# Routed w3 products from rounded halves: six experts rounded during the attention, w3 loaded ahead of w2, buffers rearranged

## The chip, the cores and the metric

One core of one Trainium2 chip runs one program. The metric is the device time of the program in microseconds (us), read as the median of several runs. A profile is one further execution, with its own time.

## The reference, cut to what matters

A layer of a vision transformer over 32 images of 36 tokens (1152 tokens, 256 features): patch embedding, attention with 16 heads and a sigmoid in place of the softmax, layer norm, and a feed-forward layer with one shared expert and eight routed ones, of which each token takes two; then a second layer norm.

```python
h = tok(x, W, b)                                  # 768 -> 256 per token
h = layernorm(h + attention(h, sign_q, sign_k, sign_v))
scores = softmax(h @ gate_w.T); idx = top_k(scores + gate_b, 2)
h1 = silu((h @ w1[e] + b1[e]) * (h @ w3[e] + b3[e]))      # HID = 352
oe = h1 @ w2[e] + b2[e]                                   # e: each of the 8 experts
out = layernorm(h + sum_k rw_k * oe[idx_k] + shared_expert(h))
```

All of it is float32. The kernel may round an operand to TensorE's faster 32-bit kind (F32R) only if it makes up for what the rounding drops: `x = x_hi + x_lo`, `w = w_hi + w_lo`, and `x w` as the three products `x_hi w_lo + x_hi w_hi + x_lo w_hi`.

## The kernel before

The work goes through these stages, each engine with an instruction list written out by hand and semaphores between them.

**Embedding** (to about 26 us). Patches and weights are loaded in slices, rounded by ScalarE (`first_hi`), the rest is formed by VectorE (`first_lo`), and TensorE does three rounded products for each (L1191). Towards the end ScalarE begins to round w1 (`round_w1`, L660).

**Attention** (to about 66 us). 16 tiles of two images (72 tokens). Per tile TensorE does scores (L1226, L1233), transposes of the tokens (L1243) and the product with the values (L1258); ScalarE the sigmoids (L642); VectorE the signed values (L881) and the residual (L889). For every 128 tokens done, a layer norm is woven in: `z_transpose` (L1268), statistics (L895), the inverse deviation on GpSimd (L536, L539), `normalise` (L903), `h1_transpose` (L1275), the copy `keep_h1T` on ScalarE (L650) and the gate's logits (L1284). ScalarE rounds the last three experts' w1 behind the sigmoids of tiles 0 to 5. GpSimd starts this stage with two memsets, the rows of ones in `hidT` and `hsT` that add the down bias (L544, L545), then forms eight pieces of `w1_lo = w1 - w1_hi` (L561, a piece is 128x352), and then alternates between deviations, queries (L553) and the other eight pieces. SyncE loads one expert's w3 behind the odd tiles and its w2 behind the even ones (L427, L430, L432).

**Shared expert beside routing** (to about 99 us). TensorE computes the shared expert in eight of nine units of 384 tokens by up to 128 hidden features (L1387) and its down product (L1406) for six of nine token tiles. VectorE gates each unit (`shared_gate`, L1022) between the steps of the routing: softmax, ranks, slots, positions, tokens and experts of the tiles, which end in the row numbers for the gathers and in the expert numbers `eid`. Its queue is one list: shift, softmax, select, gates 0 to 8, `keep_shared` (L1028), which adds the six tiles of the shared expert and the residual into `acc`.

**Routed tiles** (to about 190 us). 22 tiles of 128 rows. 18 are pure: all rows have one expert. Four (5, 9, 13 and 17) are mixed: two halves with one expert each, whose weights are loaded from memory for the occasion (L470) or copied within SBUF (L473, L474). A step of TensorE is `up(r)`, `x_transpose(r+1)`, `hid_transpose(r-1)`, `down(r-2)`. `up` of a pure tile does the w3 product in plain float32 (L1322, one operation per half of the depth) and the w1 product as three rounded ones (L1326, L1328, L1332). Each `up` and each `down` first reads the tile's expert number from SBUF into a register of TensorE's queue (L401) and works out the weights' addresses from it.

```python
for c in range(C):
    mm(ps_lo[:, u*2+1, 0:HID], xT[...c], w3s[:, c, bass.ds(e*HID, HID)], ...)
pe.wait_ge(x_hi_ready, r + 1)          # then x_hi*w1_lo, x_hi*w1_hi
pe.wait_ge(x_lo_ready, r + 1)          # then x_lo*w1_hi, last: mm1_done
```

ScalarE in a step: `keep_xT(r+1)` (copy L747, rounding L749), `keep_hidT(r-1)` (L761, L763), `silu(r)` (L755). VectorE: two bias additions per product (`gate`, L994; four in a mixed tile, L989), the rest `x_lo` of the next tile (L977), the gated product (L1004), `keep_y(r-2)` (L1011). GpSimd gathers rows (L581) and scatters the results (L589). In the first steps ScalarE also makes twelve diagonal matrices of routing weights (`diagonals`, L777).

**End.** Six token tiles are summed by TensorE from `acc` or `resid`, the shared expert and the two routed rows with the diagonals (L1521, L1414, L1526), three by VectorE (L1152); then the second layer norm and four stores.

## Time and profile before

| | us |
|---|---|
| median of 3 runs | 215.1 (214.59 to 215.34) |
| the profiled execution | 215.0 |
| its span, first to last instruction | 213.3 |

| engine | busy us | share of the span | instructions |
|---|---|---|---|
| TensorE, products (PE) | 199.1 | 93% | 1819 |
| TensorE, weight loads (PEld) | 151.4 | 71% | 1819 |
| VectorE (DVE) | 124.0 | 58% | 369 |
| ScalarE (ACT) | 102.3 | 48% | 229 |
| GpSimd (POOL) | 86.7 | 41% | 126 |

The execution's own time is 1.7 us more than its span, for what lies around it. TensorE's granted clock is 0.994 of 2.4 GHz in the mean. Products are pipelined, so their durations overlap; what a product costs is read from the distance between the starts of neighbours. A plain float32 product is two instructions in the profile, a rounded one is one. `issue` marks idle time for which the profile shows no wait; instructions of a queue itself (registers, semaphores) carry a q behind the engine.

### The profile page before, as it was taken

The page shows a single profiled execution, that of the slowest core. Times are in us where ns is not written, and L with a number is a line of the kernel's source. Part 1 is how long each engine was busy: PE and PEld are TensorE (multiplying, and loading weights), DVE is VectorE, ACT ScalarE, POOL GpSimd, SP SyncE. Part 2 cuts the span into 40 slices and gives each one's busy share as a digit, 9 for nine tenths or more (in the row PEclk, how much of TensorE's full clock was granted, in tenths as well). Part 3 has the DMA queues.
Part 4 walks back from the last instruction along what each step waited for, and adds up shares of the span by engine and source line. Part 5 has one row for each costly group of instructions (what it writes and reads, how often), then busy time and mean ns, then how long its engine had stood idle before and what let it go on. Part 6 is the DMA issues. An engine that isn't in the chain of part 4 may idle for free.

```text
span 213.3 us, 5421 instructions
## 1 busy us (share of the span) xinstructions
PE 199.1 (93%) x1819; PEld 151.4 (71%) x1819; DVE 124.0 (58%) x369; ACT 102.3 (48%) x229; POOL 86.7 (41%) x126
## 2 busy tenths in 40 slices
PE   7998997998999999899899999999999999999970
PEld 7998965776776556677588687687686687886750
DVE  1899434455445979953746555564574476441672
ACT  5866698775573172223648344443444354322032
POOL 7800099559563000043135453444355442331062
PEclk9999999999999999999999999999999999999997
DMA  6999826454456892011912363363273412011945
GB/s 210 349 369 370 291 68 196 144 151 137 138 151 214 231 354 91 0 52 32 286 54 77 106 222 126 92 236 117 88 258 77 133 56 54 25 51 57 319 165 175
DMA packets 24597, 33.70 MB, mean 158 GB/s; under 512 B 2198, under 2 KB 21243, under 8 KB 24571
## 3 DMA queue, kind: packets, MB, share of 16 engines
q1 hardware_dynamic: 22460, 27.60, 39.8%
q0 software_dynamic: 2112, 5.77, 8.4%
q8 instruction: 16, 0.26, 0.5%
q14 instruction: 9, 0.07, 0.1%
HBM read 26.67 MB, written 5.24 MB: 150 GB/s over the span
## 4 chain that ended last, share of the span: by engine, by line
PE 63%; DVE 12%; issue 10%; POOL 9%; DMA 3%; ACT 1%; SPq 0%; DVEq 0%; POOLq 0%
PE ps_hi L1358 11%; PE ps_lo L1322 11%; PE ps_lo L1309 5%; PE ps_hi L1341 3%; POOL w_lo L561 3%; PE ps_lo L1387 3%; PE ps_lo L1332 3%; PE ps_lo L1328 3%; PE ps_lo L1326 3%; PE ps_hi L1258 3%; PE ps_hi L1406 3%; PE ps_hi L1360 3%; PE ps_lo L1233 3%; PE ps_hi L1296 2%; PE ps_hi L1243 2%
## 5 line engine op out<-in xcount | busy, mean ns | idle before, releaser
L581 POOL DMA_INDIRECT xg<-h_rows,idx x22 | 21.5, 976 | 55.2 <-PE ps_hi L1296 30.6
L994 DVE TENSOR_TENSOR work<-ps_lo,scratch 128x352 f32<-128x352 f32 (+1 forms) x44 | 21.1, 518 | 27.9 <-PE ps_lo L1332 27.3
L589 POOL DMA_INDIRECT y_rows<-yb,dest x22 | 21.7, 986 | 26.9 <-DVE yb L1011 26.9
L1358 PE MATMUL ps_hi<-w2s,hidT 128*128 (+1 forms) x108 | 26.2, 379 | 0.0
L1322 PE MATMUL ps_lo<-w3s,xT 128*128 x72 | 24.8, 467 | 1.0 <-issue 1.0
L1387 PE MATMUL ps_lo<-h1T,sw 128*128 128x384 f32 (+1 forms) x72 | 25.5, 493 | 0.3 <-DVE work L1022 0.3
L642 ACT ACTIVATE scratch<-ps_lo 36x576 f32<-36x576 f32 x32 | 20.6, 644 | 9.8 <-PE ps_lo L1233 9.3
L747 ACT ACTIVATE xT<-ps_hi 128x256 f32<-128x256 f32 x22 | 8.4, 383 | 33.3 <-PE ps_hi L1296 33.3
L1358 PEld LDWEIGHTS ps_hi<-w2s,hidT 128*128 128x128 f32 (+1 forms) x108 | 19.3, 190 | 2.0
L755 ACT ACTIVATE work<-work 128x352 f32<-128x352 f32 x22 | 10.9, 497 | 15.8 <-DVE work L1004 15.8
L1387 PEld LDWEIGHTS ps_lo<-h1T,sw 128*128 128x128 f32 (+1 forms) x72 | 12.4, 181 | 8.4 <-issue 3.0
L1322 PEld LDWEIGHTS ps_lo<-w3s,xT 128*128 128x128 f32 x72 | 13.0, 189 | 7.4 <-issue 2.9
L1326 PE MATMUL ps_lo<-w_lo,x_hi 128*128 x36 | 16.4, 456 | 0.0
L561 POOL TENSOR_TENSOR w_lo<-w1s,w_hi 128x352 fp32r<-128x352 f32 x16 | 14.5, 943 | 0.1
L881 DVE TENSOR_TENSOR scratch<-ps_hi,small_t 128x128 f32<-128x128 f32 x32 | 7.7, 282 | 10.5 <-PE ps_hi L1243 10.5
L711 ACT ACTIVATE work<-ps_lo,small_t 128x384 f32<-128x384 f32 (+1 forms) x9 | 5.2, 578 | 16.6 <-PE ps_lo L1387 16.6
L1004 DVE TENSOR_TENSOR work<-work 128x352 f32<-128x352 f32 x22 | 11.4, 518 | 0.3
L1328 PE MATMUL ps_lo<-w_hi,x_hi 128*128 x36 | 11.5, 321 | 0.0
L1258 PE MATMUL ps_hi<-scratch 128*32 128x72 f32 x512 | 11.4, 229 | 0.2
L1011 DVE COPY yb<-ps_hi 128x256 f32<-128x256 f32 x22 | 9.2, 419 | 3.6 <-PE ps_hi L1358 3.4
L895 DVE BATCH_NORM_STATS2 stats<-ps_hi 128x6 f32<-128x256 f32 x9 | 3.9, 432 | 12.0 <-PE ps_hi L1268 12.0
L1341 PE MATMUL ps_hi<-ident,work 128*128 128x128 f32 (+1 forms) x66 | 10.8, 272 | 0.0
(207 smaller groups left out, 450.0 us busy)
## 6 DMA issues: line engine op xcount, KB each, us to landing
w1s<-in_w SPq DMA_DIRECT2D x8, 352.0 KB, 8.3
w3s<-in_w SPq DMA_DIRECT2D x8, 352.0 KB
scratch<-in_b SPq DMA_DIRECT2D x2, 1408.0 KB, 9.2
resid<-in_w SPq DMA_DIRECT2D x8, 352.0 KB, 3.5
yg<-y_rows SPq DMA_DIRECT2D x9, 256.0 KB, 4.7
w2s<-in_w SPq DMA_DIRECT2D x8, 256.0 KB
wp<-in_wp_T SPq DMA_DIRECT2D x4, 432.0 KB, 6.6
wp<-in_wp_T SPq DMA_DIRECT2D x6, 272.0 KB, 4.3
```

The costliest lines, as they stand in the source:

```text
L561: nc.gpsimd.tensor_tensor(w1_lo[:, at], w1s[:, at], w1_hi[:, at], ALU.subtract).then_inc(w1_lo_ready, 1)
L581: nc.gpsimd.indirect_dma_start(out=xg[:, r % 2, :], out_offset=None, in_=h1_dram, in_offset=bass.IndirectOffsetOnAxis(ap=idx[:, SLOT[r]:SL ...
L589: nc.gpsimd.indirect_dma_start(out=y_dram, out_offset=bass.IndirectOffsetOnAxis(ap=dest[:, SLOT[r]:SLOT[r] + 1], axis=0), in_=yb[:, r % 2, ...
L642: nc.scalar.activation(att[u][keys, :, queries].rearrange("k (p x) q -> k p x q", p=PAIRS), ps_lo[keys, PAIRS * u:PAIRS * (u + 1), 0:C * H ...
L994: v.tensor_tensor(dst[rows, :], ps_lo[rows, u * 2 + i, 0:HID], b13[rows, bass.ds(e * H2 + i * HID, HID)], ALU.add).then_inc(done, 1)
L1258: last = mm(ps_hi[32 * g:32 * g + 32, 0, c * TT:(c + 1) * TT], vt[u][:, h * 32:(h + 1) * 32], att[u][:, (p * C + c) * HPP + a, :], start=( ...
L1322: mm(ps_lo[:, u * 2 + 1, 0:HID], xT[:, u, c * P:(c + 1) * P], w3s[:, c, bass.ds(e * HID, HID)], start=(c == 0), stop=(c == C - 1))
L1326: mm(ps_lo[:, u * 2, 0:HID], x_hi[:, u, c * P:(c + 1) * P], w1_lo[:, bass.ds(e * C * HID + c * HID, HID)], start=(c == 0), stop=False)
L1328: mm(ps_lo[:, u * 2, 0:HID], x_hi[:, u, c * P:(c + 1) * P], w1_hi[:, bass.ds(e * C * HID + c * HID, HID)], start=False, stop=False)
L1341: last = nc.tensor.transpose(ps_hi[0:m, 1, j * P:(j + 1) * P], hid[:, u, s:s + m], ident[:, :])
L1358: last = mm(routed_y_bank(r), hidT[0:m, u, j, :], own, start=start, stop=stop)
L1387: last = mm(ps_lo[0:rows, 2 * u + j, 0:GT], sw13[:, c, at:at + rows], h1T[:, c, g * GT:(g + 1) * GT], start=(c == 0), stop=(c == C - 1))
```

## The change

- The routed w3 product of a pure tile becomes three rounded products like the one of w1, and the two are interleaved, so `up` issues twelve rounded products: eight with x_hi, then four with x_lo. It waits for x_hi ahead of its first product.
- ScalarE rounds w3 (`round_w3`): 12 pieces (six experts) behind the sigmoids of tiles 4 to 15, four in the shared expert's stage. VectorE forms `w3_lo` in place of w3 (`rest_of_w3`), one stage later: 11 pieces inside the tiles 5 to 15, piece 11 behind the last statistics, 12 and 13 behind gate 5, 14 ahead of `keep_shared(1)`, 15 behind gate 7.
- SyncE loads the eight w3 behind tiles 0 to 7 and the eight w2 behind tiles 8 to 15.
- The mixed tiles load the own half's w3 from memory too: four loads instead of three.
- Homes: `acc` is gone, sums are formed in `resid`. The six shared sums are stored to memory (`shared_dram`), since the mixed weights use that part of `resid`, and loaded back behind tile 17's up product. `hsT` moves into `scratch`, `pair_a`/`pair_b`/`at_pos` and the other routing arrays out of it, `yg`, `x_hi`, `x_lo`, `xg` and `wp` move as well.
- GpSimd's memset of `hsT` moves behind the last deviation, the one of `hidT` behind gather 1. The diagonals move from the first steps to the last two, three tiles' worth behind each, and are waited for only ahead of the last products.

```diff
             for e in range(E):
-                sp.wait_ge(av_done, 2 * e + 1)
-                load_up(w3s[:, :, e * HID:(e + 1) * HID], w3[e], weights_loaded)
-                sp.wait_ge(av_done, 2 * e + 2)
+                sp.wait_ge(av_done, e + 1)
+                load_up(w3s[:, e * C * HID:(e + 1) * C * HID].rearrange("p (c n) -> p c n", c=C), w3[e], w3_loaded[e])
+            for e in range(E):
+                sp.wait_ge(av_done, E + e + 1)
                 load_down(e, w2[e], weights_loaded)
...
+            for t in range(SF):
+                sp.wait_ge(y_ready, t + 1)
+                sp.dma_start(shared_dram[t * P:(t + 1) * P, :], resid[:, t, :]).then_inc(shared_stored, 16)
...
-                    sp.wait_ge(h1_stored, 16 * NT)
-                    sp.wait_ge(y_ready, SF)
+                    sp.wait_ge(shared_stored, 16 * SF)
                     sp.wait_ge(sup_done, UNITS - 1)
-                for at, w, x in ((mix_w1[:, 0], w1, own), (mix_w1[:, 1], w1, e), (mix_w3, w3, e)):
+                for at, w, x in ((mix_w1[:, 0], w1, own), (mix_w1[:, 1], w1, e), (mix_w3[0], w3, own), (mix_w3[1], w3, e)):
...
+            sp.wait_ge(mm1_done, MIX_POS[-1] + 1)
+            sp.dma_start(resid[:, 0:SF, :], shared_dram.rearrange("(t p) d -> p t d", p=P)).then_inc(shared_back, 16)
...
-            link(nc.gpsimd.memset(hidT[TAIL:TAIL + 1, :, NHC - 1, :], 1.0))
-            nc.gpsimd.memset(hsT[TAIL:TAIL + 1, :, NHC - 1, :], 1.0).then_inc(ones_ready, 1)
-            pool.wait_ge(ones_ready, 1)
...
+            pool.wait_ge(rstd_ready, NT)
+            pool.wait_ge(av_done, NA)
+            nc.gpsimd.memset(hsT[TAIL:TAIL + 1, :, NHC - 1, :], 1.0).then_inc(ones_ready, 1)
+            pool.wait_ge(ones_ready, 1)
...
+                if r == 1:
+                    nc.gpsimd.memset(hidT[TAIL:TAIL + 1, :, NHC - 1, :], 1.0).then_inc(hid_ones_ready, 1)
...
+            def round_w3(i):
+                act.wait_ge(w3_loaded[i // C], 16)
+                at = slice(i * HID, (i + 1) * HID)
+                nc.scalar.activation(w3_hi[:, at], w3s[:, at], ACT.Copy).then_inc(w3_hi_ready, 1)
...
+                if W3_TILE <= t < W3_TILE + C * W3_EARLY:
+                    round_w3(t - W3_TILE)
...
+                if C * W3_EARLY + i - 3 < C * E:
+                    round_w3(C * W3_EARLY + i - 3)
...
             def diagonals(j):
                 act.wait_ge(rw_ready, 1)
+                act.wait_ge(mm1_done, MIX_POS[-1] + 1)
...
             silu(0, 0)
-            diagonals(0)
             keep_hidT(0, 0)
             silu(1, 1)
-            diagonals(1)
             for r in range(2, LOOP0):
                 step(r, r % 2)
-                diagonals(r)
-            for j in range(LOOP0, len(SUMMED)):
-                diagonals(j)
...
             for r in range(LOOP1, R):
                 step(r, r % 2)
+                for j in range((r - LOOP1) * 3, (r - LOOP1 + 1) * 3):
+                    diagonals(j)
             keep_hidT(R - 1, (R - 1) % 2)
...
+            def rest_of_w3(i):
+                at = slice(i * HID, (i + 1) * HID)
+                dve.wait_ge(w3_hi_ready, i + 1)
+                v.tensor_tensor(w3_lo[:, at], w3s[:, at], w3_hi[:, at], ALU.subtract).then_inc(w3_lo_ready, 1)
...
+                if W3_TILE < t <= W3_TILE + C * W3_EARLY:
+                    rest_of_w3(t - W3_TILE - 1)
...
             statistics(NT - 1)
+            for i in range(NA - W3_TILE - 1, C * W3_EARLY):
+                rest_of_w3(i)
...
             def keep_shared(t):
                 dve.wait_ge(mm2_done, t + 1)
-                v.tensor_tensor(acc[:, t, :], y_bank(t), resid[:, t, :], ALU.add).then_inc(y_ready, 1)
+                if t == 0:
+                    dve.wait_ge(h1_stored, 16 * NT)
+                v.tensor_tensor(resid[:, t, :], y_bank(t), resid[:, t, :], ALU.add).then_inc(y_ready, 1)
...
             shared_gate(5)
+            rest_of_w3(12)
+            rest_of_w3(13)
             weigh()
             keep_shared(0)
             find_tokens()
             shared_gate(6)
             find_experts()
+            rest_of_w3(14)
             keep_shared(1)
             keep_shared(2)
             shared_gate(7)
+            rest_of_w3(15)
...
-                for c in range(C):
-                    mm(ps_lo[:, u * 2 + 1, 0:HID], xT[:, u, c * P:(c + 1) * P],
-                       w3s[:, c, bass.ds(e * HID, HID)], start=(c == 0), stop=(c == C - 1))
-                pe.wait_ge(x_hi_ready, r + 1)
+                pe.wait_ge(x_hi_ready, r + 1)
+                pairs = ((0, w1_hi, w1_lo), (1, w3_hi, w3_lo))
+                for c in range(C):
+                    for bank, hi, lo in pairs:
+                        at = bass.ds(e * C * HID + c * HID, HID)
+                        mm(ps_lo[:, u * 2 + bank, 0:HID], x_hi[:, u, c * P:(c + 1) * P], lo[:, at],
+                           start=(c == 0), stop=False)
+                        mm(ps_lo[:, u * 2 + bank, 0:HID], x_hi[:, u, c * P:(c + 1) * P], hi[:, at],
+                           start=False, stop=False)
                 pe.wait_ge(x_lo_ready, r + 1)
                 for c in range(C):
-                    last = mm(ps_lo[:, u * 2, 0:HID], x_lo[:, u, c * P:(c + 1) * P],
-                              w1_hi[:, bass.ds(e * C * HID + c * HID, HID)], start=False, stop=(c == C - 1))
+                    for bank, hi, lo in pairs:
+                        last = mm(ps_lo[:, u * 2 + bank, 0:HID], x_lo[:, u, c * P:(c + 1) * P],
+                                  hi[:, bass.ds(e * C * HID + c * HID, HID)], start=False, stop=(c == C - 1))
                 last.then_inc(mm1_done, 1)
```

## Rows read from the trace of the kernel before

**Rows 1.** The page's chain of waits, shares of the span by engine.

```profile
PE 63%; DVE 12%; issue 10%; POOL 9%; DMA 3%; ACT 1%; SPq 0%; DVEq 0%; POOLq 0%
```

**Rows 2.** Stages: length, then busy us (instructions) of each engine, clock, DMA.

```profile
36.00:66.00 30.00, 28.95 (x684) 21.07 (x685) 14.03 (x56) 19.22 (x33) 19.80 (x26) 1.00 0.51 148
66.60:90.10 23.50, 22.07 (x110) 13.67 (x108) 20.47 (x79) 9.11 (x18) 0.74 (x2) 1.00 0.56 187
101.00:189.50 88.50, 87.50 (x489) 66.41 (x489) 50.83 (x120) 39.70 (x116) 36.40 (x38) 1.00 0.38 123
```

**Rows 3.** Timeline of a pure tile: start, duration, engine, line, operation [idle before].

```profile
141.62 0.42 ACT L749 ACTIVATE x_hi<-xT 128x256 fp32r<-128x256 f32 x1
142.42 1.00 PEld L1322 LDWEIGHTS ps_lo<-w3s,xT 128*128 128x128 f32 x4
142.63 1.35 PE L1322 MATMUL ps_lo<-w3s,xT 128*128 x4
143.98 0.32 PE L1328 MATMUL ps_lo<-w_hi,x_hi 128*128 x1
144.78 0.38 PE L1296 MATMUL ps_hi<-ident,xg 128*128 128x128 f32 x2
```

**Rows 4.** Behind a mixed tile; two lines of TensorE's queue (ns min/median/max).

```profile
139.82 0.50 ACT L755 ACTIVATE work<-work 128x352 f32<-128x352 f32 x1 [1.34 <-DVE work L1004]
141.23 0.19 PEld L1358 LDWEIGHTS ps_hi<-w2s,hidT 128*128 128x128 f32 x1
...
L401 PEldq TENSOR_LOAD <-eid x44: 299/307/1027, 97.7 to 189.3; - x44
...
L1326 PEldq FUSED_REGOPS  x36: 46/53/60, 99.0 to 184.3; - x36
```

**Rows 5.** Timeline of ScalarE and TensorE in attention tile 5.

```profile
39.05 0.50 ACT L660 ACTIVATE w_hi<-w1s 128x352 fp32r<-128x352 f32 x1
39.57 0.38 ACT L650 ACTIVATE h1T<-ps_hi 128x256 f32<-128x256 f32 x1
40.16 0.61 PE L1284 MATMUL ps_hi<-small_t,h1T 128*128 128x8 f32 x4
```

**Rows 6.** VectorE's line L1004, two SBUF operands: ns min/median/max.

```profile
L1004 DVE TENSOR_TENSOR work<-work x22: 509/519/526, 102.5 to 188.1; 128x352 f32<-128x352 f32 x22
```

**Rows 7.** Timeline of GpSimd's start and what waits for it.

```profile
26.41 0.31 POOL L544 MEMSET hidT<- 1x256 f32 x1 [16.66 <-PE ps_hi L1191]
...
27.48 7.18 POOL L561 TENSOR_TENSOR w_lo<-w1s,w_hi 128x352 fp32r<-128x352 f32 x8
...
34.35 0.49 DVE L881 TENSOR_TENSOR scratch<-ps_hi,small_t 128x128 f32<-128x128 f32 x2 [0.66 <-PE ps_hi L1243]
...
36.10 0.44 PE L1275 MATMUL ps_hi<-ident,resid 128*128 128x128 f32 x2 [1.14 <-DVE resid L903]
```

**Rows 8.** Line L581, the gathers: time from issue to landing.

```profile
DMA to landing us min/median/max: 2.7/3.4/6.0
```

**Rows 9.** Timeline of VectorE's list and TensorE's waits for it.

```profile
67.72 0.22 DVE L939 TENSOR_REDUCE lmax<-ps_hi 128x7 f32<-128x56 f32 x1 [0.22 <-PE ps_hi L1284]
...
70.09 0.44 PE L1275 MATMUL ps_hi<-ident,resid 128*128 128x128 f32 x2 [0.27 <-DVE resid L903]
...
88.46 0.60 DVE L1022 SCALAR_TENSOR_TENSOR work<-ps_lo,small_t,work 96x384 f32<-96x384 f32 x1
...
90.09 1.54 PE L1406 MATMUL ps_hi<-w2s,hsT 128*128 128x256 f32 x6 [0.71 <-DVE acc L1028]
```

**Rows 10.** Timeline: six diagonals, and the last tile's copy and down product.

```profile
114.05 1.85 ACT L777 ACTIVATE diag<-ident,rw 128x128 f32<-128x128 f32 x6
...
188.66 0.50 ACT L755 ACTIVATE work<-work 128x352 f32<-128x352 f32 x1 [0.84 <-DVE work L1004]
...
190.20 0.38 ACT L761 ACTIVATE hidT<-ps_hi 128x256 f32<-128x256 f32 x1 [1.04 <-PE ps_hi L1341]
...
191.09 0.41 PEld L1358 LDWEIGHTS ps_hi<-w2s,hidT 128*128 128x128 f32 x2
```

More of the change, by code:

```diff
@@ L97, in vit_layer @@
         zT = h1T
+        with ExitStack() as late:
+            x_lo = late.enter_context(nc.sbuf_tensor("x_lo", [P, 2, C * P], F32R))
         lex = sb("lex", [P, NT, E])
@@ L106, in vit_layer @@
         work = sb("work", [P, 6 * HID])
+        w3_hi = sb("w3_hi", [P, WN], F32R)
+        with ExitStack() as late:
+            yg = late.enter_context(nc.sbuf_tensor("yg", [P, NT, TOP, D], F32))
+        w1_hi = sb("w1_hi", [P, WN], F32R)
+        POS = 2 * NT * E * E
+        with ExitStack() as early:
+            pos_space = early.enter_context(nc.sbuf_tensor("pos_space", [P, POS], F32))
         hidT = sb("hidT", [P, 2, NHC, P])
         yb = sb("yb", [P, 2, D])
+        with ExitStack() as early:
+            id_space = early.enter_context(nc.sbuf_tensor("id_space", [P, (NT - len(MIXED)) * TOP * P], F32))
         diag = sb("diag", [P, NT - len(MIXED), TOP, P])
+        x_hi = sb("x_hi", [P, 2, C * P], F32R)
+        xg = sb("xg", [P, 2, D])
+        sb("rest_of_hT", [P, HTN - 2 * NHC * P - 2 * D - (NT - len(MIXED)) * TOP * P - 2 * C * P - 2 * D])
         ident = sb("ident", [P, P])
@@ L149, in vit_layer @@
         sel_qk = sb("sel_qk", [P, C, HPP])
-        WN = E * C * HID
         sw13 = sb("sw13", [P, C, H2])
-        w3s = sb("w3s", [P, C, E * HID])
+        with ExitStack() as early:
+            w3s = early.enter_context(nc.sbuf_tensor("w3s", [P, WN], F32))
+        w3_lo = sb("w3_lo", [P, WN], F32R)
         with ExitStack() as early:
@@ L157, in vit_layer @@
         w2s = sb("w2s", [P, NHC, NE * D])
-        HTN = C * TOK // IMG * PL
-        with ExitStack() as early:
-            hT_all = early.enter_context(nc.sbuf_tensor("hT_all", [P, HTN], F32))
+        patch = wp[:, :, D:WP]
         hT = hT_all[:, :].rearrange("p (c t) -> p c t", c=C)
         hT_images = hT_all[:, :].rearrange("p (c i s) -> p c i s", c=C, s=PL)
-        acc = sb("acc", [P, NT, D])
-        x_hi = sb("x_hi", [P, 2, C * P], F32R)
-        x_lo = sb("x_lo", [P, 2, C * P], F32R)
-        sb("rest_of_hT", [P, HTN - NT * D - 4 * C * P])
-        WP = D + TOK
-        with ExitStack() as early:
-            wp = early.enter_context(nc.sbuf_tensor("wp", [P, KC, WP], F32))
-        with ExitStack() as late:
-            yg = late.enter_context(nc.sbuf_tensor("yg", [P, NT, TOP, D], F32))
-        w1_hi = sb("w1_hi", [P, WN], F32R)
-        xg = sb("xg", [P, 2, D])
-        hsT = sb("hsT", [P, 2, NHC, GT])
-        patch = wp[:, :, D:WP]
         QN = C * HPP * CH
@@ L274, in vit_layer @@
         weights_loaded = sem("weights_loaded")
+        w3_loaded = [sem(f"w3_loaded{e}") for e in range(E)]
+        w3_hi_ready = sem("w3_hi_ready")
+        w3_lo_ready = sem("w3_lo_ready")
+        hid_ones_ready = sem("hid_ones_ready")
+        shared_stored = sem("shared_stored")
+        shared_back = sem("shared_back")
         ones_ready = sem("ones_ready")
@@ L1148, in combine @@
                 dve.wait_ge(yg_loaded[t], 16)
-                dve.wait_ge(y_ready, t + 1)
+                dve.wait_ge(shared_back, 16)
                 dve.wait_ge(rw_ready, 1)
                 for k, done in enumerate((mix0_ready, mix_ready)):
-                    v.scalar_tensor_tensor(out=acc[:, t, :], in0=yg[:, t, k, :], scalar=rw[:, k, t:t + 1],
-                                           in1=acc[:, t, :], op0=ALU.mult, op1=ALU.add).then_inc(done, 1)
+                    v.scalar_tensor_tensor(out=resid[:, t, :], in0=yg[:, t, k, :], scalar=rw[:, k, t:t + 1],
+                                           in1=resid[:, t, :], op0=ALU.mult, op1=ALU.add).then_inc(done, 1)
                     dve.wait_ge(done, MIXED.index(t) + 1)
@@ L1313, in up @@
                 if mixed is not None:
-                    pe.wait_ge(mix_up_loaded, mixed * 12)
+                    pe.wait_ge(mix_up_loaded, mixed * 16)
                     for c in range(C):
-                        halves(u * 2 + 1, c, w3s[:, c, bass.ds(e * HID, HID)], mix_w3[:, c, :])
+                        halves(u * 2 + 1, c, mix_w3[0][:, c, :], mix_w3[1][:, c, :])
                     for c in range(C):
@@ L1519, in begin_sum @@
                 if t < SF:
-                    pe.wait_ge(y_ready, t + 1)
-                mm(sum_of(t), ident[:, :], acc[:, t, :] if t < SF else resid[:, t, :], start=True, stop=False)
+                    pe.wait_ge(shared_back, 16)
+                mm(sum_of(t), ident[:, :], resid[:, t, :], start=True, stop=False)
             def end_sum(t):
```

48 lines of the change are left out of this document (31 added, 17 removed).

## The prediction

> **What bounds the kernel now.** I read the chain of waits first. It gives TensorE 63%, VectorE 12%, "issue" 10% and GpSimd 9% [rows 1]: mostly a TensorE kernel, with stretches that belong to somebody else. The table by stage separates them [rows 2]. From 36 to 66 us (attention) TensorE is busy 28.95 of 30.00 us, VectorE 14.03 and GpSimd 19.80. From 66.6 to 90.1 us (shared expert beside routing) VectorE is busy 20.47 of 23.50 us, and it carries the routing arithmetic as one dependent list, so whatever is put into its queue here is time. From 101 to 189.5 us (the 22 routed tiles) TensorE is busy 87.50 of 88.50 us; the missing microsecond goes with one slow read of an expert number by its queue, 1.03 us instead of 0.31 [rows 4]. Time can be won by shortening TensorE in the third stretch, and lost by lengthening VectorE in the second.
>
> **The routed products.** One pure tile [rows 3]: its w3 product starts at 142.63 us, the second of its six rounded w1 products at 143.98, the next transpose at 144.78. Five products in 0.80 us make 0.16 us each, so all six take 0.96, and the unrounded w3 product took 2.15 - 0.96 = 1.19 us. The new w3 product is three rounded products for each of two depth halves, of the same shape: 0.96 us. Gain 0.23 us per pure tile; the four mixed tiles (5, 9, 13, 17) keep unrounded products and gain nothing. There are 18 pure tiles.
>
> Four of them, the ones behind a mixed tile, get nothing either. There the SiLU runs 139.82 to 140.32 us and the load for the down product that comes behind it starts at 141.23, 0.91 us later [rows 4]. That distance is TensorE's queue: it waits for the SiLU before the transposes, and behind that reads the expert number (TENSOR_LOAD, 0.31 us) and works out addresses before it can issue the down product. The SiLU there follows the mixed tile's four bias additions and not the tile that gets shorter, so 0.23 us won ahead of it is waited away. So 14 x 0.23 = 3.22 us is gained. Of that I take back 0.2 us at tiles 0 and 1, where the SiLU of tile 0 is as late as the products that it is needed behind; bounds 0 and 0.46 (two tiles' gain).
>
> **What the products now wait for.** Until now the w3 product needed only xT and hid both halves' making. Now the first product needs x_hi: it is ready at 142.04 us (141.62 + 0.42) and TensorE's load for that tile starts at 142.42 [rows 3]. 0.38 us is left, and it doesn't shrink with the shorter product, since both ends are counted from the previous x transpose. x_lo is needed behind eight products, 1.26 us into the tile, and is hidden. TensorE's queue gets two more register operations per tile (eight instead of six, 0.05 us each, [rows 4]) and one more semaphore instruction, which I take at the same 0.05. Where the queue is just in time, behind the four mixed tiles, the semaphore instruction stands ahead of the first product: 4 x 0.05 = 0.2 us. Bounds: 0, and all three in all 18 tiles, 2.7 us.
>
> **Rounding in attention.** ScalarE gets 12 roundings of 128x352 behind the sigmoids of tiles 4 to 15, 0.50 us each like the w1 rounding at 39.05 [rows 5]. It is busy 19.22 of 30 us there [rows 2], and most fall into gaps. One doesn't: in tile 5 the w1 rounding (39.05), the new w3 rounding and the copy of h1T (39.57 to 39.95) stand in one row, and TensorE's logits start at 40.16. The copy ends 0.50 later, at 40.45: +0.35 us with the semaphore. Bounds 0 and 0.5. VectorE gets 11 subtractions of two SBUF operands at 0.52 us (as its product of the same shape, [rows 6]) behind the residuals; with 16 us idle there I count them as hidden. If they are not, TensorE loses at most what lies in the tiles with the shortest gaps, 4 x 0.5 = 2 us.
>
> At this place a page speaks against the change. The row first: GpSimd's w1 subtractions take 7.18 us for eight, 0.90 each [rows 7], in a stretch in which VectorE's operands come from PSUM. The Trainium skill, GPSIMD Engine Reference, Key points, says that GpSimd shares its SBUF interfaces with VectorE and contends with instructions that have two SBUF inputs, as the new subtractions are. No row of the kernel before has the two together, so I keep it as a rival below.
>
> **GpSimd's start.** The two memsets of the rows of ones (26.41 to 27.48 us) are the first things in the chain that ends in TensorE's longest stall of the attention: memsets, eight subtractions, the deviation, the normalisation, the transpose at 36.10 behind 1.14 us of idle [rows 7]. They go to later places, where nobody waits (behind the last deviation, and behind gather 1). The subtractions start 1.07 us earlier, but VectorE does the next tile's values up to 34.84 before it normalises, so the transpose comes at 35.44: -0.66 us. Bounds 0 and 1.07. h1T being late in tile 5 (+0.35) stands behind it, so the two add.
>
> **Loads.** w3 comes one expert per tile and w2 behind it: the same bytes in 16 tiles, and the last weight load is still the one of w2 behind tile 15. The store of the six shared rows and its way back, and the fourth weight load per mixed tile, are new. The first mixed loads go out behind the stores, later by the landing of one, and are needed four tiles of 4 us on; gathers take 2.7 to 6.0 us to land [rows 8] and have two tiles, some 7 us. The reload of 0.75 MB can start when tile 17's products are done and is needed at the end of tile 21. I count all of it at 0; without that cover a gather that lands 1.5 us later than the worst one seen stalls one tile by about 0.5 us. The slow read of 1.03 us [rows 4] falls while the first mixed loads are in flight. The loads move, so it can vanish or meet another read: 0, bounds -1 and +1.
>
> **VectorE between attention and the tiles.** Two subtractions stand ahead of the first shift: piece 10 before the last statistics, piece 11 behind them. The shift starts at 67.72 us with 0.22 idle ahead of it [rows 9]; 2 x 0.52 less the idle and the overlap with the statistics' tail leaves +0.64 us. It reaches TensorE through the last normalisation, whose transpose is already waited for at 70.09. Pieces 12 and 13 stand between the gate that starts at 88.46 and the first shared sum, for which TensorE idles 0.71 us up to 90.09 [rows 9]: 2 x 0.52 = +1.04 us, whole. Pieces 14 and 15 come where TensorE has a shared product to do: 0. Bounds of the three: 0 (if the idle of 3 us in this stretch takes them) and 6 x 0.52 = 3.1 us.
>
> **The end.** The twelve scaled diagonals (six take 1.85 us, [rows 10]) move from the first tiles to the last two. The first six fit ahead of tile 20's copy, which waits for its transposes. The last six stand between the SiLU of tile 21 (ends 189.16) and its hidden copy (190.20): the copy starts at 191.05, and TensorE's last down product, loaded at 191.09, follows at 191.65. Behind it hang the last scatter and the reload of all rows: +0.55 us. Bounds 0 and 0.83.
>
> **Sum.** -3.22 + 0.2 + 0.2 + 0.35 - 0.66 + 0.64 + 1.04 + 0.55 = -0.90 us. The profiled execution took 215.0 us (span 213.3), the median of the runs is 215.1 (214.59 to 215.34). Forecast 215.0 - 0.9 = 214.1 us.
>
> **The rivals.** (B) VectorE's pieces cost nothing: they slide into waits that the changed order makes anyway. For it: 3 us idle in the stretch; against it: the idle is in pieces of 0.2 to 0.7 us and the chain of waits runs over VectorE. Then -0.90 - 0.64 - 1.04: 212.4 us.
> (C) The tiles don't get shorter, because TensorE's queue or x_hi sets their pace. Twelve products with dynamic operands at 0.16 us are issued where four long passes of 0.30 us (1.19 over four) used to give the queue time. It decides from the point at which x_hi plus issue takes over 0.38 us. Behind a mixed tile it is so already; against it in the other tiles is that six such products ran at 0.16 us without a gap. Then the 3.22 and the 0.2 of tiles 0 and 1 fall away: -0.90 + 3.02 = +2.1, 217.1 us, slower.
> (D) In part: either x_hi comes 0.07 us late in each of 14 tiles (1.0 us), or GpSimd's deviations are held up by subtractions with two SBUF inputs. Four of them stand ahead of a transpose that TensorE waits for, 0.3 us each, 1.2 us. Then 215.1 to 215.3 us. By the page named above the second is what happens; the first needs no page.
>
> **Chances.** Forecast 0.43, B 0.20, C 0.13, D 0.24. Two runs of this kernel can be told apart from about 0.3%, 0.65 us. Faster: three quarters of the forecast, B: 0.52. Same: a fifth of the forecast and most of D: 0.30. Slower: C and the tails of the others: 0.18. The range 212.0 to 216.6 holds B and D whole and leaves out most of C.
>
> **What would show it.** In a pure tile the distance from the first up product to the next x transpose should be 1.92 instead of 2.15 us, without idle of TensorE ahead of it (if idle: C). The tile behind a mixed one should keep its length. The transpose that stood at 36.10 should stand near 35.44. Routing should end (the first gather) about 1.4 us later; if it is not later, B. GpSimd's w1 subtractions should stay at 0.94 us; if longer, D. The last down product should stand behind the diagonals. The prediction is wrong in its core if pure tiles gain less than 0.15 us, or if routing loses over 2.5 us.

## The result and the profile after

The kernel after took 214.15 us (median of 6 runs, 213.85 to 214.43), the kernel before beside it 215.1 (6 runs, 214.59 to 215.34): ratio 0.995, 95% interval 0.9934 to 0.9966. A second measurement gave 214.0 against 215.33, ratio 0.9945 (0.9928 to 0.9962). The profiled execution took 214.26 us, its span 212.5.

The page of the kernel after, busy time and the shares of its chain of waits by engine:

```profile
PE 197.4 (93%) x1855; PEld 155.3 (73%) x1855; DVE 133.4 (63%) x385; ACT 109.2 (51%) x245; POOL 88.4 (42%) x126
...
PE 62%; DVE 16%; ACT 7%; DMA 6%; issue 4%; POOL 1%; SPq 1%; DVEq 0%; ACTq 0%
```

Against [rows 1], VectorE and ScalarE have grown in the chain (12 to 16%, 1 to 7%), GpSimd has shrunk (9 to 1%). The stages of [rows 2], here at the places that they have now (length, busy us and count of PE, PEld, DVE, ACT, POOL, clock, DMA share, GB/s):

```profile
36.00:66.00 30.00, 28.61 (x683) 20.59 (x682) 20.41 (x64) 25.11 (x46) 20.36 (x24) 1.00 0.53 150
67.40:91.70 24.30, 21.81 (x108) 13.47 (x106) 21.74 (x82) 10.66 (x22) 1.47 (x3) 1.00 0.53 179
102.50:188.50 86.00, 85.02 (x523) 69.96 (x523) 51.08 (x120) 38.30 (x112) 36.50 (x39) 1.00 0.48 153
```

The middle stage is longer (VectorE's pieces), the tiles are 2.5 us shorter, and in attention ScalarE is busy 25.11 of 30 us instead of 19.22. Timelines of the kernel after, at the places of [rows 7], [rows 5] and [rows 9] (start, duration, engine, line, operation, idle before and what ended it):

```profile
26.93 7.17 POOL L583 TENSOR_TENSOR w_lo<-w1s,w_hi 128x352 fp32r<-128x352 f32 x8 [17.18 <-PE ps_hi L1243]
35.80 0.44 PE L1327 MATMUL ps_hi<-ident,resid 128*128 128x128 f32 x2 [0.35 <-DVE resid L940]
...
39.13 0.48 ACT L693 ACTIVATE w_hi<-w3s 128x352 fp32r<-128x352 f32 x1
39.64 0.38 ACT L678 ACTIVATE h1T<-ps_hi 128x256 f32<-128x256 f32 x1
40.17 0.58 PE L1336 MATMUL ps_hi<-small_t,h1T 128*128 128x8 f32 x4 [0.25 <-ACT h1T L678]
...
47.74 0.50 ACT L693 ACTIVATE w_hi<-w3s 128x352 fp32r<-128x352 f32 x1
48.26 0.38 ACT L678 ACTIVATE h1T<-ps_hi 128x256 f32<-128x256 f32 x1
48.79 0.41 PE L1320 MATMUL ps_hi<-ident,h1T 128*128 128x128 f32 x2 [0.20 <-ACT h1T L678]
...
89.76 0.95 DVE L947 TENSOR_TENSOR w_lo<-w3s,w_hi 128x352 fp32r<-128x352 f32 x2
91.18 0.41 DVE L1076 TENSOR_TENSOR resid<-ps_hi,resid 128x256 f32<-128x256 f32 x1
91.74 0.45 PE L1461 MATMUL ps_hi<-w2s,scratch 128*128 128x256 f32 x1 [1.59 <-DVE resid L1076]
```

Read each line for the idle time in its brackets. The first transpose of an h1 tile (L1327) waits 0.35 us instead of 1.14. Two rounding operations (L693) now stand directly ahead of a copy of h1T that TensorE waits for. The third shared sum makes TensorE wait 1.59 us instead of 0.71.

Step by step, by the starts of the same operations in both profiles (after minus before, each step being what is added since the step above it):

| up to | operation, before and after | step |
|---|---|---|
| end of embedding | first scores 26.28, 26.77 | +0.49 |
| GpSimd's start | first h1 transpose 36.10, 35.80 | -0.79 |
| tile 5 | second h1 transpose 40.63, 40.61 | +0.28 |
| tile 9 | fifth z transpose 48.45, 48.79 | +0.36 |
| end of attention | eighth z transpose 64.30, 64.85 | +0.21 |
| pieces 10, 11 | last h1 transpose 70.09, 70.87 | +0.23 |
| pieces 12, 13 | third shared down product 90.09, 91.74 | +0.87 |
| routed tiles | last hidden transpose 189.68, 188.63 | -2.70 |
| last diagonals | last down product 192.38, 191.61 | +0.28 |
| the end | last instruction of the compute engines 210.00, 209.27 | +0.04 |

### The profile page after: what moved, and what is told of

Same layout as the page of the kernel before. It is cut to its first block, busy times and chain, and to the rows that moved or that the text cites. A ratio compares the mean times of both kernels' runs of the same rounds, so it can differ in the third digit from the quotient of the medians.

```text
span 212.5 us, 5578 instructions
## 1 busy us (share of the span) xinstructions
PE 197.4 (93%) x1855; PEld 155.3 (73%) x1855; DVE 133.4 (63%) x385; ACT 109.2 (51%) x245; POOL 88.4 (42%) x126
## 4 chain that ended last, share of the span: by engine, by line
PE 62%; DVE 16%; ACT 7%; DMA 6%; issue 4%; POOL 1%; SPq 1%; DVEq 0%; ACTq 0%
PE ps_hi L1413 12%; PE ps_lo L1378 6%; PE ps_lo L1385 5%; PE ps_lo L1380 5%; PE ps_lo L1361 5%; PE ps_hi L1243 5%; ACT scratch L670 4%; PE ps_hi L1394 3%; PE ps_hi L1461 3%; PE ps_hi L1415 3%; PE ps_lo L1442 3%; DMA wp<-in_wp_T 3%; PE ps_hi L1348 2%; PE ps_lo L1285 2%; DMA yg<-y_rows 2%
## 5 line engine op out<-in xcount | busy, mean ns | idle before, releaser
L1413 PE MATMUL ps_hi<-w2s,hidT 128*128 (+1 forms) x108 | 26.7, 385 | 0.5 <-issue 0.5
L1378 PE MATMUL ps_lo<-w_lo,x_hi 128*128 x72 | 25.7, 359 | 0.5 <-issue 0.5
L1380 PE MATMUL ps_lo<-w_hi,x_hi 128*128 x72 | 23.1, 323 | 0.0
L583 POOL TENSOR_TENSOR w_lo<-w1s,w_hi 128x352 fp32r<-128x352 f32 x16 | 15.1, 978 | 17.2 <-PE ps_hi L1243 17.2
L1413 PEld LDWEIGHTS ps_hi<-w2s,hidT 128*128 128x128 f32 (+1 forms) x108 | 19.2, 190 | 3.9 <-issue 1.9
L1378 PEld LDWEIGHTS ps_lo<-w_lo,x_hi 128*128 128x128 f32 x72 | 13.5, 187 | 3.1 <-issue 2.5
L1385 PE MATMUL ps_lo<-w_hi,x_lo 128*128 x72 | 14.5, 323 | 0.0
L1380 PEld LDWEIGHTS ps_lo<-w_hi,x_hi 128*128 128x128 f32 x72 | 13.6, 189 | 0.2
L1385 PEld LDWEIGHTS ps_lo<-w_hi,x_lo 128*128 128x128 f32 x72 | 12.1, 188 | 0.0
```

What stands on the lines that cost most here:

```text
L583: nc.gpsimd.tensor_tensor(w1_lo[:, at], w1s[:, at], w1_hi[:, at], ALU.subtract).then_inc(w1_lo_ready, 1)
L1378: mm(ps_lo[:, u * 2 + bank, 0:HID], x_hi[:, u, c * P:(c + 1) * P], lo[:, at], start=(c == 0), stop=False)
L1380: mm(ps_lo[:, u * 2 + bank, 0:HID], x_hi[:, u, c * P:(c + 1) * P], hi[:, at], start=False, stop=False)
L1385: last = mm(ps_lo[:, u * 2 + bank, 0:HID], x_lo[:, u, c * P:(c + 1) * P], hi[:, bass.ds(e * C * HID + c * HID, HID)], start=False, stop=(c ...
L1413: last = mm(routed_y_bank(r), hidT[0:m, u, j, :], own, start=start, stop=stop)
```

## The experiments

"Path" is the distance from the first scores to the last down product in the profile; it leaves out the embedding and the end. "Slow read" is the longest read of an expert number by TensorE's queue in the steps of tiles 1 and 2 (the usual one takes 0.31 us). Ratios are to the kernel before, run beside each.

| kernel | median us (runs) | ratio, 95% interval | first scores | path | slow read |
|---|---|---|---|---|---|
| before | 215.1 (6) | | 26.28 | 166.11 | 1.03 |
| before again | 214.12 (1) | | 26.07 | 166.01 | 0.84 |
| after | 214.15 (6) | 0.9950, 0.9934 to 0.9966 | 26.77 | 164.84 | 1.02 |
| after again | 214.0 (6) | 0.9945, 0.9928 to 0.9962 | 26.71 | 164.29 | 0.61 |
| w3 product plain | 217.26 (6) | 1.0103, 1.0070 to 1.0136 | 26.82 | 167.14 | 0.56 |
| memsets, 2.06 us | 216.73 (12) | 1.0061, 1.0036 to 1.0086 | 26.06 | 168.10 | 1.28 |
| memsets, 1.15 us | 214.62 (12) | 0.9964, 0.9943 to 0.9985 | 26.71 | 165.55 | 1.02 |
| no subtractions for w3 | 212.69 (6) | 0.9878, 0.9855 to 0.9901 | 26.11 | 164.30 | 0.80 |
| pieces 10 to 15 on GpSimd | 216.26 (7) | 1.0064, 1.0034 to 1.0093 | 26.18 | 166.93 | 0.93 |
| h1T copied first | 213.5 (10) | 0.9930, 0.9909 to 0.9951 | 26.57 | 164.00 | 1.12 |
| last diagonals late | 213.71 (7) | 0.9926, 0.9899 to 0.9953 | 26.73 | 164.50 | 0.98 |
| expert number early | 212.24 (5) | 0.9859, 0.9838 to 0.9879 | 26.61 | 163.19 | none |
| pieces 10 to 13 later | 212.63 (6) | 0.9871, 0.9841 to 0.9900 | 26.35 | 163.95 | 1.11 |
| the last three and the copy | 210.83 (6) | 0.9787, 0.9752 to 0.9822 | 26.54 | 161.21 | none |

The median of the kernel before lies between 215.1 and 215.5 us in the four sets of runs, and the slow read moves the path by up to 0.8. So single terms below are read from the step between neighbouring operations, against the second profile of the kernel after, and the medians serve as the check on the sum.

**The kernel before again.**

> The kernel before, profiled a second time. Question: is the embedding of the kernel after really 0.49 us longer (its second slice of products starts at 9.60 instead of 9.16 us, the first scores at 26.90 instead of 26.41 us), or does it differ from one execution to the next by that much? If it is scatter, the first scores here lie anywhere in 26.4 to 26.9 us and the span in 213.3 +- 0.5 us. If it is a cost of the rearranged buffers or stage, they are at 26.4 again, within 0.1 us. Also: does the slow read of an expert number, 1.03 us instead of 0.31, stand at the same tile (107 us) again, or elsewhere?

The first scores stand at 26.07. In the twelve profiles of the kernel after and its variants, which all have the same embedding, they stand between 26.06 and 26.82. The 0.49 us of the table is inside this scatter of 0.76 us. The means differ by 0.34 us (26.17 of the two profiles before, 26.51 of the twelve); whether any of that is the change's stays open. The span, 212.4 us, is 0.4 below what was expected; 0.45 of the 0.9 against the first profile lies between the last down product and the first end sum. The slow read is the same one as in the first profile, of tile 2's up product.

**The w3 product plain again.**

```
-  pairs = ((0, w1_hi, w1_lo), (1, w3_hi, w3_lo))   # six products each
+  mm(ps_lo[:, u*2+1, 0:HID], xT[...c], w3_lo as F32, ...)   # ahead of the wait for x_hi
```

> The kernel after, but the w3 product of the 18 pure tiles is one plain float32 product from xT again, ahead of the wait for x_hi, as in the kernel before; the roundings, subtractions, loads and homes of the change stay (its weights are w3's small remainder, so this part of the result is changed). Theory of the forecast: 14 of 18 pure tiles lose 0.21 to 0.23 us, and the extra semaphore instruction behind the mixed tiles goes: +2.6 to +3.0 us against the kernel after (214.15), so 216.8 to 217.2 us. Rival, all 18 tiles gain from the change: +4.1 us, 218.3. Rival, the gain of the tiles is small and came from elsewhere: under +1.5 us.

The path is 167.14 instead of 164.29, +2.85 us, with slow reads of nearly equal length (0.56 and 0.61). The median is 3.26 us higher, just above the 3.0 that the theory allowed. The profile has another 0.75 us between the last down product and the first end sum (9.39 instead of 8.64), a stretch that took 7.98 to 9.39 us in the fourteen profiles and that the edit doesn't touch; that this is the rest of the 3.26 is argued, not shown. The rounded w3 product is worth 2.85 us, 14 x 0.23 less the 0.4 that the forecast took off (2.82), and not the 4.1 of all 18 tiles.

**Memsets in front of GpSimd's start**, in two sizes.

```
+  nc.gpsimd.memset(work[TAIL:TAIL+1, 0:2*P], 1.0)      # 256 numbers, waited for
+  nc.gpsimd.memset(work[TAIL:TAIL+1, 2*P:...], 1.0)    # waited for
```

> The kernel after with two memsets of one row (256 and 764 numbers), written to an unused place, ahead of GpSimd's first w1 subtraction, where the kernel before had its two; the ones the kernel needs stay at their new places. Theory: GpSimd's start moves by 1.07 us and the transpose of the first h1 tile by 0.7 to 0.8 us: +0.75 us against the kernel after, 214.9 us. Rival, the 0.79 us seen at that transpose came from another cause (the first deviations, or the earlier end of the embedding): +0.2 us or less.

The second memset was larger than the expectation says: 1856 numbers and 1.64 us, so GpSimd began 2.06 us later against the first scores. By the end of the routing it had lost 2.99 us, of which 1.80 at the first h1 transpose and 2.98 at the second. The windows of that kernel, in three-microsecond stretches, show where the rest is from:

```profile
34.00:37.00 3.00, 0.85 (x34) 0.67 (x34) 1.19 (x4) 2.59 (x5) 2.92 (x5) 0.97 0.79 198
37.00:40.00 3.00, 3.00 (x30) 1.75 (x34) 0.07 (x2) 0.94 (x2) 1.34 (x1) 0.50 0.17 58
40.00:43.00 3.00, 3.00 (x91) 2.38 (x92) 2.25 (x10) 2.90 (x7) 1.95 (x3) 0.96 0.36 90
```

TensorE does next to nothing for 2.15 us (0.85 us busy of three), and in the next stretch its granted clock is 0.50, that is 1.2 GHz: 30 products in three microseconds where the following stretch has 91. The 1.19 us lost behind the first transpose fall in this stretch. In two of the twelve runs the clock's mean was 0.991 instead of 0.979 to 0.988, and these took 215.7 us, a microsecond less than the median.

> The kernel after with two memsets in front of GpSimd's first w1 subtraction again, now of the sizes that the kernel before had there (one row of 256 and of 768 numbers); in the run before this one the second had 1856 numbers and took 1.64 us, GpSimd started 2.06 us later, TensorE waited 2.15 us for the first h1 transpose, and its granted clock stood at 0.50 for the three us behind that. Theory: start 1.07 us later, transpose 0.79 us later against the first scores, TensorE's wait 1.1 us and its clock stays at 1.00, so +0.8 us against the kernel after. Rival (the clock falls after any such wait that is followed by the h1 transpose): +1.5 us or more.

With the old sizes GpSimd starts 1.15 us later against the first scores and the first h1 transpose comes 0.89 us later; TensorE waits 1.25 us for it and its clock stays at 1.00. Timeline, then windows:

```profile
36.63 0.44 PE L1332 MATMUL ps_hi<-ident,resid 128*128 128x128 f32 x2 [1.25 <-DVE resid L945]
```

```profile
35.00:38.00 3.00, 1.75 (x49) 1.18 (x40) 0.99 (x4) 2.30 (x6) 2.92 (x4) 1.00 0.76 218
38.00:41.00 3.00, 3.00 (x93) 2.21 (x91) 1.95 (x8) 2.93 (x6) 1.59 (x4) 1.00 0.28 68
```

Of the 0.89 us, 0.26 are gone by the second h1 transpose and 0.63 stay to the end of the routing; the median is 0.62 us higher. So moving the memsets is worth some 0.6 us, and the late copy in tile 5 costs its quarter of a microsecond only since TensorE no longer waits before it: the two don't add.

**No subtractions for w3.**

```
-  rest_of_w3(...)             # all sixteen
-  pairs = (..., (1, w3_hi, w3_lo))
+  pairs = (..., (1, w3_hi, w3_hi))
```

> The kernel after without VectorE's 16 subtractions for w3; the tiles' product x_hi w3_lo reads w3_hi a second time, so TensorE's work is the same (the remainder of w3 is left out of the result). Theory: pieces 10 and 11 cost 0.23 us, pieces 12 and 13 0.87, the others nothing: -1.1 us against the kernel after, 213.05 us. Rival, the subtractions in attention cost too, since two of them are stretched to 1.46 and 1.61 us beside GpSimd's 2.1 us operations, and GpSimd's w1 pieces 13 to 15 to 1.29: -1.6 to -2.0 us. Rival, the waits in the routing swallow what is taken out: 0 to -0.3 us.

Against the second profile of the kernel after, attention gives nothing back: -0.60 at the first scores, -0.58 at the second h1 transpose. The last h1 transpose gains 0.22 us and the third shared down product 0.87. The path hides that, since TensorE once stopped in the products with the values (L1302, 0.45 us of "issue") and lost 0.76 us there; no other profile has this. From there to the end of attention the distance stays within 0.02 us. The median is 1.3 us lower, 0.9878 against 0.9945. Pieces 10 to 13 cost 1.1 us, the twelve others nothing.

**Pieces 10 to 15 on GpSimd.**

```
+  for i in range(10, C*E):    # behind GpSimd's memset
+      pool.wait_ge(w3_hi_ready, i+1)
+      nc.gpsimd.tensor_tensor(w3_lo[:, at], w3s[:, at], w3_hi[:, at], ALU.subtract)
-  rest_of_w3(10) ... rest_of_w3(15)   # on VectorE
   round_w3: the last four two at a time
```

> The kernel after with w3's pieces 10 to 15 subtracted by GpSimd behind its memset at the end of the attention, instead of by VectorE in the routing; ScalarE rounds the last two experts two pieces at a time. Theory (each subtraction in VectorE's one list there is time, GpSimd is idle there): -0.23 - 0.87 = -1.1 us against the kernel after. Rival (contention: GpSimd's subtractions of 0.93 us each, with two operands in SBUF, hold up VectorE's routing steps beside them, as its 2.1 us operation stretched one of VectorE's from 0.52 to 1.46): two to four steps longer by 0.5 us, 0 to +1 us net.

It became 2.3 us slower: the rival's mechanism, at more than twice its size. Five of VectorE's routing steps and GpSimd's pieces, in the timeline of this kernel:

```profile
70.45 0.99 DVE L1007 TENSOR_TENSOR pos_space<-biased 128x448 f32<-128x448 f32 x1
71.36 1.34 DVE L1008 TENSOR_TENSOR pos_space<-biased 128x448 f32<-128x448 f32 x1
...
80.92 0.95 DVE L1091 TENSOR_SCALAR room<-count_i 128x8 int32<-128x8 int32 x1
83.70 0.89 DVE L1105 TENSOR_TENSOR id_space<-id_space,jump 128x72 f32<-128x72 f32 x1
84.62 0.85 DVE L1107 TENSOR_TENSOR place<-place,id_space 128x72 f32<-128x72 f32 x1
...
70.02 2.20 POOL L603 TENSOR_TENSOR w_lo<-w3s,w_hi 128x352 fp32r<-128x352 f32 x2
80.04 1.81 POOL L603 TENSOR_TENSOR w_lo<-w3s,w_hi 128x352 fp32r<-128x352 f32 x2 [7.82 <-ACT w_hi L698]
83.57 1.82 POOL L603 TENSOR_TENSOR w_lo<-w3s,w_hi 128x352 fp32r<-128x352 f32 x2 [1.72 <-ACT w_hi L698]
```

The same steps in the second profile of the kernel after:

```profile
71.19 0.61 DVE L1003 TENSOR_TENSOR pos_space<-biased 128x448 f32<-128x448 f32 x1
71.72 0.62 DVE L1004 TENSOR_TENSOR pos_space<-biased 128x448 f32<-128x448 f32 x1
...
80.60 0.17 DVE L1087 TENSOR_SCALAR room<-count_i 128x8 int32<-128x8 int32 x1
...
82.59 0.23 DVE L1101 TENSOR_TENSOR id_space<-id_space,jump 128x72 f32<-128x72 f32 x1
82.86 0.23 DVE L1103 TENSOR_TENSOR place<-place,id_space 128x72 f32<-128x72 f32 x1
```

Five steps beside GpSimd's pieces take 5.02 us instead of 1.86, 3.16 more. Less the pieces that VectorE no longer does (-1.1) this is +2.1; the start of the tiles moved by +2.05 (1.52 + 0.53 at the first x transpose).

**h1T copied first.**

```
+  keep_h1T(n)                 # ahead of round_w3(t - W3_TILE)
```

> The kernel after with ScalarE's copy of h1T ahead of the w3 rounding in each tile of the attention. Theory (the rounding makes the copy late, which the logits of tile 5 and the z transpose of tile 9 wait for: 0.28 + 0.36 us; the end of the attention another 0.17): -0.65 to -0.8 us. Rival (the copy itself waits for its transposes, so what stands ahead of it is free, and ScalarE's later rounding then holds up the next sigmoid by as much): 0 us.

Tile 5 gains 0.26 us, tile 9 0.35, the end of attention 0.16: 0.77 in all. 0.48 of it is hidden in this profile by a slow read of 1.12 us instead of 0.61; the median is 0.5 us lower. The theory holds.

**The expert number of the down product read early.**

```
   up(r, u, mix_up)
+  e_down = expert_of(pe, r - 2) if r >= 2 else None
   x_transpose(r + 1, 1 - u)
```

> The kernel after with the expert number of each down product read into its register right behind the up products, ahead of TensorE's waits for the x and hidden transposes. Theory (behind a mixed tile TensorE's queue waits for the SiLU and only then reads the number, 0.3 us, and works out addresses, so four tiles get no shorter): the four tiles gain 0.2 to 0.3 us each, -0.8 to -1.2 us. Rival (the number's read is hidden in the queue's lead in any case, and the four tiles are as long as the SiLU's chain makes them): 0 us. Should the read ahead of the transposes hold these up in pure tiles: up to 18 x 0.05 us longer, +0.9.

Between the x transposes of tiles 7 and 8, 11 and 12, 15 and 16, 19 and 20, 0.20 us each are gained, and nothing in the other pure tiles. What TensorE's weight loads wait for in the down products (L1413), in the tiles of the kernel after and of this one (us in total, times, longest):

```profile
PEld ps_hi L1413 <- issue: 1.5, 5, 0.8
```

```profile
PEld ps_hi L1413 <- issue: 0.4, 1, 0.4
```

Four waits of 0.19 us are gone, which the kernel before doesn't have in its pure tiles. The fifth, of 0.8, was behind the slow read; there the path gains another 0.33 us. The 0.4 in the second answer is the last tile's down product, which starts at 190.42 us in the kernel after, just outside the stretch, with the same wait. Another read took 0.88 us in this profile, at 165.91, and no tile there is longer for it. The path is 1.10 us shorter and the median 1.76, ratios 0.9859 against 0.9945. The 0.66 us between them may be that the measure's profile had one of the shortest slow reads (0.61 us); that is argued, not shown.

**The last six diagonals late.**

```
   for r in range(LOOP1, R): step(r, r % 2); diagonals 0 to 2 once
   keep_hidT(R - 1, ...)
+  diagonals(3), diagonals(4), diagonals(5)
```

> The kernel after with the last three token tiles' diagonals (six of them) behind the copy of the last tile's hidden transpose instead of ahead of it. Theory (they make that copy and the last down product late; 0.30 us seen between the two kernels, 0.55 forecast): the last down product 0.3 to 0.55 us earlier, end of the program as much earlier, -0.3 to -0.5 us. Rival (the end hangs on the reload of the shared rows or on the last gathers, which the transfer decides): the down product earlier, the end within 0.1 us.

From the last x transpose to the last down product it takes 9.40 us instead of 9.68. To the last instruction it is 26.89 instead of 27.29, 0.40 less, but a stretch behind the last down product differs by more than that from profile to profile (7.98 to 9.39), and the median (-0.3) can't tell this from nothing. That the down product comes earlier is shown, that the end follows it isn't.

**Pieces 10 to 13 later.**

```
-  rest_of_w3(10) to (13) at their places
   keep_shared(2)
+  rest_of_w3(12), (13)
   shared_gate(7); rest_of_w3(15)
+  rest_of_w3(11); keep_shared(3); rest_of_w3(10)
```

> The kernel after with VectorE's w3 pieces 10 to 13 moved behind the last step of the routing: 12 and 13 behind the third shared sum, where VectorE waits 1.73 us for ScalarE, 11 behind the gate of the eighth unit, 10 behind the fourth sum. Nothing is left out. Theory (a piece costs its time only where VectorE's list is what TensorE waits for): -0.23 - 0.87 = -1.1 us against the kernel after, as with the pieces left out. Rival (the first up product waits for w3_lo, or the sums wait behind the pieces): what is won at 91.7 us is lost before 100.5 us, -0.3 us or less.

The last h1 transpose gains 0.22 us, the third shared down product 0.87. Its wait is that of the kernel before again:

```profile
90.21 1.53 PE L1461 MATMUL ps_hi<-w2s,scratch 128*128 128x256 f32 x6 [0.71 <-DVE resid L1074]
```

0.18 us are lost again by the x transposes, so 0.91 stay. The median is 1.4 us lower, 0.9871 against 0.9945.

**Four edits at once** (the copy, the number, the diagonals, the pieces).

> The kernel after with four edits at once: h1T copied ahead of the w3 rounding, the expert number of the down product read early, the last six diagonals late, the pieces 10 to 13 behind the routing. If the gains are of separate places and add: -0.8 - 1.2 - 0.3 - 1.1 = -3.4 us against the kernel after, 210.7 us. If one takes the place of another (the earlier routing uncovers a gather, the shorter tiles uncover x_hi or the queue): 211.5 to 212.5 us.

210.83 us, 2.1% faster than the kernel before (interval 1.8 to 2.5%) and 3.2 us faster than the kernel after. One of the six runs took 213.51 us; the median of the other five is 210.61. The path is 3.08 us shorter; the edits' own steps are 0.77 + 1.1 + 0.28 + 0.91 = 3.06. They add.

## Why the prediction was right, and where it wasn't

The time (214.1 forecast, 214.15 measured) and the mechanism of the tiles were right. Several terms were missed by 0.1 to 0.5 us in both directions and cancelled (rounding in attention +0.5 and an embedding that was 0.49 longer in this profile, against -0.6 for VectorE's pieces and -0.3 for the end), so the agreement to 0.05 us is luck.

- **The routed products, -3.22 + 0.2 + 0.2.** Right: -2.70 between the profiles, 2.85 by the plain product put back. From one x transpose to the next, a pure tile takes 3.84 us where it took 4.04; tile 6, before and after:

```profile
119.92 0.44 PE L1296 MATMUL ps_hi<-ident,xg 128*128 128x128 f32 x2
123.96 0.38 PE L1296 MATMUL ps_hi<-ident,xg 128*128 128x128 f32 x2
...
120.85 0.44 PE L1348 MATMUL ps_hi<-ident,xg 128*128 128x128 f32 x2
124.68 0.38 PE L1348 MATMUL ps_hi<-ident,xg 128*128 128x128 f32 x2
```

  Four tiles gain 0.02 us only, and the early read shows that the cause is the one named, the number read behind the wait for the SiLU [rows 4]. They are the second tiles behind the mixed ones (7, 11, 15, 19); the forecast said "behind" loosely, and the distance that it wanted to see shrink to 1.92 us was of tile 11, one of these four: it went to 2.02, with the first product 0.10 us later. That sign was met in no tile: between tiles 3 and 20 the distance is 2.02 to 2.13 us in the pure ones. In tile 6 it hardly moves (2.14 to 2.12), and the saving stands ahead of it, the first product coming 1.71 instead of 1.90 us behind the x transpose. Of the two terms of 0.2 us that were taken back, the one at the first tiles is seen (against the plain product, tiles 0 to 2 gain 0.49 us together, not three times 0.21); the one for the semaphore instruction isn't, since the four tiles are no longer than before.
- **What the products wait for.** x_hi never set the pace: in the stretch of the tiles none of TensorE's products waits for it, and from the end of the x_hi rounding to the tile's first weight load it is never less than 0.38 us, as the forecast worked out. Rival C has no row for it.
- **Rounding in attention, +0.35.** Tile 5 cost 0.28. The step that failed is that only one rounding stands in the way: the same row of rounding, copy and wait stands in tile 9 (+0.36), and a late sigmoid at the end adds 0.21. The forecast looked at the one tile where two roundings meet; in tile 9 one was enough. With the copy first 0.77 us of the 0.85 are gone.
- **GpSimd's start, -0.66.** -0.79 at the transpose, but 0.6 behind tile 5. "The two add" was wrong.
- **Pieces 10 to 15, +0.64 and +1.04.** +0.23 and +0.87, by omission and by moving alike. Both terms were mis-sized, for one reason. In the list a piece takes 0.43 us (from its start to the next one's), and there was idle time ahead of both the last statistics and the shift (0.22 us each in the profile's brackets, 0.31 counted from start to start); the forecast took 0.52 for a piece and took off only the one idle time of [rows 9]. Two pieces of 0.43 are the 0.87 of the second term, and less 2 x 0.31 the 0.23 of the first:

```profile
67.31 0.51 DVE L947 TENSOR_TENSOR w_lo<-w3s,w_hi 128x352 fp32r<-128x352 f32 x1
67.75 0.42 DVE L932 BATCH_NORM_STATS2 stats<-ps_hi 128x6 f32<-128x256 f32 x1
68.09 0.51 DVE L947 TENSOR_TENSOR w_lo<-w3s,w_hi 128x352 fp32r<-128x352 f32 x1
68.51 0.21 DVE L985 TENSOR_REDUCE lmax<-ps_hi 128x7 f32<-128x56 f32 x1
```

  That VectorE's list is time here was right; B is refuted. The first gather, wanted some 1.4 us later, came 1.68 later (91.39 to 93.06), 1.19 of it behind the first scores.
- **The pieces within attention, 0.** Right: leaving them out gained nothing.
- **Contention.** The row first. VectorE's pieces beside GpSimd's queries of 2.12 us, in the kernel after:

```profile
39.35 2.12 POOL L575 TENSOR_TENSOR scratch<-hT_all,sel_qk 128x1152 f32<-128x1152 f32 x1
...
40.39 1.46 DVE L947 TENSOR_TENSOR w_lo<-w3s,w_hi 128x352 fp32r<-128x352 f32 x1
```

  And the line of all pieces (ns min/median/max):

```profile
L947 DVE TENSOR_TENSOR w_lo<-w3s,w_hi x16: 507/527/1614, 40.4 to 97.0; 128x352 fp32r<-128x352 f32 x16
```

  The median piece takes 527 ns, the longest 1614. The piece at 40.39 ends 0.38 us after the query (41.47). The Trainium skill, GPSIMD Engine Reference, Key points, says that the two engines share SBUF interfaces, and the traces agree. GpSimd was held too, as rival D had it. The inverse deviations in the kernel after, and in the one without the subtractions:

```profile
L564 POOL TENSOR_TENSOR rstd<-var_eps,half_neg x9: 548/573/712, 34.3 to 69.4; 128x1 f32<-128x1 f32 x9
...
L564 POOL TENSOR_TENSOR rstd<-var_eps,half_neg x9: 548/550/574, 33.7 to 69.3; 128x1 f32<-128x1 f32 x9
```

  Four of the nine take 0.70 to 0.71 us instead of 0.55, and two of the sixteen w1 pieces 1.29 instead of 0.94 (the sign of D that the forecast named). So D's mechanism is there, at half its size per operation, and it cost nothing: without the subtractions attention is no shorter. In attention VectorE had idle time for its own stretching, too. Where it has none, the same thing cost 3.16 us.
- **Loads, 0.** The slow read didn't vanish but moved from the up product of tile 2 to the down product of tile 0, with nearly no net effect between the two profiles. It is a scatter of 0.7 us (0.56 to 1.28) that the forecast's bounds of 1 us covered. The fourth weight load cost nothing: a mixed tile takes 4.46 us before and after.
- **The end, +0.55.** +0.28. The mechanism held, the size didn't:

```profile
187.61 0.50 ACT L794 ACTIVATE work<-work 128x352 f32<-128x352 f32 x1 [0.84 <-DVE work L1050]
...
188.02 1.84 ACT L817 ACTIVATE diag<-ident,rw 128x128 f32<-128x128 f32 x6
189.77 0.36 ACT L800 ACTIVATE hidT<-ps_hi 128x256 f32<-128x256 f32 x1
...
190.42 1.16 PEld L1413 LDWEIGHTS ps_hi<-w2s,hidT 128*128 128x128 f32 x6 [0.41 <-issue]
```

  From the SiLU to the hidden copy 2.16 us pass instead of 1.54 [rows 10]: 0.62 late and not 0.85, since ScalarE's operations overlap by 0.09 us at either end. From the copy to the load of the down product it is 0.65 instead of 0.89: before, the queue was later than the copy, and that slack took another 0.24. From the load to the last of the six products another 0.10 us is made up, so that product comes 0.28 late.

## What to carry to other kernels

A shorter product is worth its saving only in the steps whose queue isn't waiting for something else: look for the register reads and address arithmetic that stand behind a semaphore wait, and move them ahead of it (here 1.1 us). Work that is put into "idle" engines costs by its place in their queue, not by their busy share: the same twelve roundings cost 0.85 us ahead of a copy and 0.08 behind it, four subtractions 1.1 us before a dependent list and 0.2 behind it. Work for GpSimd with both operands in SBUF isn't free for VectorE: put it where VectorE has slack.
